# First attention: the values of the last four slots of a group weighed on ScalarE

## The diff under test

In the first attention VectorE weighs only the values of slots 0 to 3 of a group. Those of slots 4 to 7 are weighed on ScalarE, right behind the exponential that makes the weights: one multiplication for each slot and head, 32 a group, each over 128 partitions and 32 elements, in place, with its scale read from the 128 weights in memory. A new semaphore, raised after slots 5 and 7, tells TensorE when slots 4 and 5, and 6 and 7, can be summed. ScalarE waits for its own exponential first. The second weighing on VectorE raises the old semaphore by three, so that its count stays as it was.

```diff
@@ sums_of (TensorE)
             for s in slots:
-                if s % 2 == 0:
+                if dot and s in (4, 6):
+                    pe.wait_ge(act_msg, 4 * (j - lo) + 2 * h + s // 2 - 1)
+                elif s % 2 == 0:
                     pe.wait_ge(msg_ready, now(j - shift_j, 4 * h + s // 2, 8))
@@ on_scalar
                 nc.scalar.activation(ends[:, :, :, DH], sh(shift[h]), ACT.Exp).then_inc(weight_ready, 1)
+                if dot:
+                    act.wait_ge(weight_ready, now(i, h))
+                    for s in range(4, GROUP):
+                        for d in range(HEADS):
+                            ins = nc.scalar.mul(ends[:, s, d, 0:DH], ends[:, s, d, 0:DH], ends[:, s, d, DH:])
+                        if s % 2:
+                            ins.then_inc(act_msg, 1)
                 if more:
                     if not dot:
                         source_scores(act, *more)
                     widen(act, *more)
@@ weigh_values (VectorE)
             nc.vector.tensor_tensor(val, val, pair[:, :, :, DH:].to_broadcast([P, 2, HEADS, DH]),
-                                    ALU.mult).then_inc(msg_ready, 1)
+                                    ALU.mult).then_inc(msg_ready, 3 if dot and q == 1 else 1)
@@ dot_on_vector
                 weigh_values(dve, j, h, 1)
-                weigh_values(dve, j, h, 2)
                 add(dve, j, h, 0, tiles)
                 if more:
                     multiply_keys(dve, *more, 2)
-                weigh_values(dve, j, h, 3)
                 add(dve, j, h, 1, tiles)
```

More of the change, by code:

```diff
@@ L709, in build @@
     shifted, weight_ready, msg_ready = sem("shifted"), sem("weight_ready"), sem("msg_ready")
+    act_msg = sem("act_msg")
     mark_ready, kept, halves_set = sem("mark_ready"), sem("kept"), sem("halves_set")
```

## What the kernel has to compute

```python
q = (x @ Wq + bq).reshape(n, HEADS, DIM_OUT)
k = (x @ Wk + bk).reshape(n, HEADS, DIM_OUT)
v = (x @ Wv + bv).reshape(n, HEADS, DIM_OUT)
scores = jnp.einsum('ehd,ehd->eh', q[src], k[dst]) / jnp.sqrt(jnp.asarray(DIM_OUT, dtype=x.dtype))
m = jax.ops.segment_max(scores, dst, num_segments=n)
e = jnp.exp(scores - m[dst])
z = jax.ops.segment_sum(e, dst, num_segments=n)
p = e / jnp.maximum(z[dst], 1e-16)
out = jax.ops.segment_sum(v[src] * p[:, :, None], dst, num_segments=n)
```

## Where the time went without the edit

| What | Value |
| --- | --- |
| time, median of 3 runs (lowest to highest) | 9194.31 us (9184.31 to 9197.78) |
| the profiled execution's own time, and its span | 9186.35 us, 9184.6 us |
| busy over the span: PE, DVE, ACT, POOL | 6307.1 (69%), 5566.8 (61%), 1641.3 (18%), 4490.8 (49%) us |
| L1062, the score reduction: 110 times, first and last start | 617.0 us, 2506.6 us; 2280 ns each |
| window 1000 to 1400 us: PE, DVE, ACT, POOL busy | 310.32, 324.50, 89.20, 185.87 us |
| the same window: granted TensorE clock | 0.75 |
| L693, the sums of the first two slots of a group (4 instructions), at 1012.32 and at 1029.25 us | 1.13 us, 2.10 us |

### Profiler output for the unedited kernel

The page is one execution under the profiler, slowest core; times in us unless marked ns, Lnnn a source line. Parts: engine busy times, 40 slices in busy tenths (PEclk is TensorE's granted clock), DMA queues, the critical chain, the costliest instruction groups (busy, mean ns, idle before and its releaser), DMA issues. The chain is left out here.

```text
span 9184.6 us, 94632 instructions
## 1 busy us (share of the span) xinstructions
PE 6307.1 (69%) x24717; PEld 3695.0 (40%) x24717; DVE 5566.8 (61%) x13040; ACT 1641.3 (18%) x5142; POOL 4490.8 (49%) x4606
## 2 busy tenths in 40 slices
PE   1587777777736666677877799866666566666664
PEld 1245555555523333344444444433333344444442
DVE  8778888888874655543433344433333666666667
ACT  0122222222210000000000055300000333333331
POOL 0014444444446667766666511366666244444440
PEclk9987777777768888888888899877777877777777
DMA  0355545554443333343333444433333533333334
GB/s 7 102 174 140 141 136 141 139 140 137 124 143 89 90 89 90 91 108 118 116 114 114 115 159 163 136 91 92 92 92 91 130 88 85 87 88 86 86 88 96
DMA packets 446242, 1012.45 MB, mean 110 GB/s; under 512 B 98363, under 2 KB 213607, under 8 KB 439072
## 3 DMA queue, kind: packets, MB, share of 16 engines
q0 software_dynamic: 240960, 702.53, 29.0%
q1 hardware_dynamic: 204768, 303.99, 10.1%
HBM read 845.66 MB, written 160.28 MB: 110 GB/s over the span
## 5 line engine op out<-in xcount | busy, mean ns | idle before, releaser
L693 PE MATMUL psum<-rows,oh 128*128 128x257 f32 (+2 forms) x8800 | 3276.2, 477 | 1646.7 <-issue 1073.7
L693 PEld LDWEIGHTS psum<-rows,oh 128*128 128x128 f32 x8800 | 1773.6, 229 | 2949.5 <-issue 2712.5
L700 DVE TENSOR_TENSOR acc<-acc,psum 128x264 f32 (+2 forms) x3520 | 1490.6, 423 | 1575.9 <-PE psum L693 789.0
L672 POOL DMA_INDIRECT rows<-qv_tab,src_i x880 | 875.1, 994 | 1594.6 <-PE psum L693 827.0
L672 POOL DMA_INDIRECT rows<-xh_tab,src_i x880 | 833.0, 947 | 1005.1 <-PE psum L693 656.2
L789 PE MATMUL psum<-ident,ones 128*128 128x512 bf16 x3069 | 1278.4, 447 | 0.0
L672 POOL DMA_INDIRECT rows<-h_tab,src_i x880 | 889.7, 1011 | 430.9 <-issue 238.4
L672 POOL DMA_INDIRECT rows<-h_tab,wts x880 | 873.1, 992 | 431.3 <-issue 240.8
L672 POOL DMA_INDIRECT rows<-hw_tab,rel_i x880 | 868.9, 987 | 410.9 <-issue 240.2
L700 DVE TENSOR_TENSOR kh<-kh,psum 128x257 f32 x880 | 371.6, 422 | 785.5 <-PE psum L693 420.4
L849 PE MATMUL psum<-kh,oht 128*128 x1760 | 680.4, 526 | 1.6 <-issue 1.6
(11 more groups left out here) (331 smaller groups left out, 7328.6 us busy)
## 6 DMA issues: line engine op xcount, KB each, us to landing
wts<-hots SPq DMA_DIRECT2D x220, 256.0 KB
hw_tab<-acc SPq DMA_DIRECT2D x50, 1024.0 KB, 4.1
part_tab<-rows SPq DMA_DIRECT2D x50, 512.0 KB
rows<-part_tab SPq DMA_DIRECT2D x50, 512.0 KB, 5.4
hots<-oh SPq DMA_DIRECT2D x74, 256.0 KB, 2.8
rows<-qv_tab,src_i POOLq DMA_INDIRECT x880
rows<-h_tab,src_i POOLq DMA_INDIRECT x880
rows<-h_tab,wts POOLq DMA_INDIRECT x880
```

What stands on the lines that cost most here:

```text
L672: nc.gpsimd.indirect_dma_start(rows[:, b, 0:width], None, table, bass.IndirectOffsetOnAxis(index, 0)).then_inc(ring[b], 16)
L693: nc.tensor.matmul(psum[:, banks[b % len(banks)], 0:width], oh[:, b // GROUP, b % GROUP], rows[:, b, at:at + width], start=True, stop=True ...
L700: nc.vector.tensor_tensor(to, to, psum[:, banks[b % len(banks)], 0:width], ALU.add).then_inc(acc_done, 1)
```

## Expected

VectorE was taken to set the pace in the first attention, in a ring with TensorE. A win of 0.6 us less 0.1 us for touches, 0.5 us times 110, is 55 us: 9140 us, range 9070 to 9250.

## On the chip

Run time went up by 0.99%.

| | time, us | range, runs |
| --- | --- | --- |
| before | 9188.65 | 9184.31 to 9197.78, 6 |
| after | 9281.77 | 9262.42 to 9294.86, 6 |

The ratio is 1.0099, with a 95% interval of 1.0086 to 1.0112: about 93 us slower, where about 50 us faster was forecast. The profiled execution took 9292.17 us, with a span of 9290.3 us. The score reduction starts 110 times, from 617.8 to 2604.4 us, so a group now takes (2604.4 - 617.8) / 109 = 18.23 us against 17.34 before. That is 0.89 us for each of 109 steps, 97 us of the 106 us between the two profiled executions (9292.17 and 9186.35 us): the loss lies in the first attention.

The account below looks back on a forecast made before the run.

Parts of the forecast that it names:

- ScalarE makes 32 operations in 6.7 us, 0.21 us from start to start: On ScalarE behind the exponential of each group: 32 small multiplications start 0.21 us apart, 6.7 us together.
- Weighed by 1018.4, the last sums done near 1019.5, just where the score reduction ends: In one traced group, ScalarE's four slots are weighed at 1018.4, TensorE's last sums end near 1019.5, the score reduction about 1019.4.
- ScalarE's work costs 0.1 us a group: ScalarE's added work just fits in each group; 0.1 us is taken off the 0.6 us win for small touches.
- casts and marks of ScalarE that come later: ScalarE's work behind the multiplications, about 1.7 us, ends near 1020.1, before the next turned one-hots need it.
- VectorE's shorter list wins 0.6 us a group, some 66 us: Two weighings of 0.685 us leave VectorE in each of 110 groups; of the 1.37 us some 0.6 us is won.
- the weighing ahead of the third product with the keys gives nothing: VectorE's third product starts at 1014.45, just after its keys end on TensorE at 1014.32, so removing that weighing wins nothing.
- the 0.8 us expected at the fourth product: VectorE's fourth product starts at 1016.99, its keys end at 1016.07, so 0.8 to 0.9 us can be won.
- The lower clock: At 1.2 GHz the first two slots' sums take 2.10 instead of 1.13 us, TensorE binds sooner, win only 0.4 us.
- The strongest way to slower: Each ScalarE operation takes 0.25 us, 8.0 us in all, holding last sums 1.3 us late: 9250 us; slower in all 0.27.

## Review

### Why the prediction was wrong

It said 9140 us and it was 9281.77: the wrong direction. The main cause: the 32 small multiplications a group slow the kernel by being on ScalarE at all, whether or not anything waits for them, by about 1.1%, while the two weighings taken off VectorE gave back 0.1%. The prediction had the first at 0.1 us a group and the second at 0.6. Point by point, steps first named as the prediction put them:

- **ScalarE makes 32 operations in 6.7 us, 0.21 us from start to start.** Right: 6.89 us, 307 ns each and 0.215 us apart. The Trainium skill, "ScalarE: Activation LUTs", section "What ACT_TABLE_LOAD costs", gives figures from which one with one pointer operand is estimated at 306 ns and the distance at 213 ns; by that, this trace agrees.
- **Weighed by 1018.4, the last sums done near 1019.5, just where the score reduction ends.** Roughly right. That is 7.2 us from the exponential's start to the weighed slots; in one group of the trace after it took 7.24 (1015.63 to 1022.87), the last sums ended 0.2 us after the reduction, and the turn of the scores stood right behind them. This fit was taken as what decides ScalarE's cost, and it does not: the next point is the step that failed.
- **ScalarE's work costs 0.1 us a group.** Wrong, and the main cause of the outcome: it costs 0.9. With 32 multiplications a group on spare columns, no other engine waiting for them and all weighing still on VectorE, the kernel took 9277.33 us, 1.11% more than before. With them, TensorE's signals for two of its results, the one-hots and the running maxima that it turns (transposes), come some 3 us after the recorded ends of the turns; VectorE's wait for the maxima rose from 0.24 to 2.76 us a group in the kernel after. The loss follows the number of small instructions, not ScalarE's busy time: 32 multiplications with a scale from memory (6.9 us a group) cost 1.11% and 32 by a constant (5.2 us) 1.07%, 56 by a constant (6.9 us) 1.68%, six long casts (6.3 us) 0.09%, which is within the noise. The one touch that the prediction did name, casts and marks of ScalarE that come later, is small: with them held back and no multiplication added the kernel took 0.18% more, 17 us.
- **VectorE's shorter list wins 0.6 us a group, some 66 us.** Also wrong. With the last four slots not weighed at all and no work on ScalarE the time was 0.9991 of before (0.9981 to 1.0001), 8 us. VectorE did shed 1.3 us a group (14.07 to 12.8, read from 1000 to 1400 us). The waits for the key products took back 0.94 us of it (0.82 to 1.76) and those for the best scores 0.36 (1.24 to 1.60). One reading held: the weighing ahead of the third product with the keys gives nothing, as the wait there rose by 0.69 us, one weighing's time (0.69 to 1.38 us a group, 1000 to 2400 us). The other failed: of the 0.8 us expected at the fourth product little reached the time, though VectorE waited there only 0.12 us more. The prediction held the rest of the group fixed, and it did not stay so: TensorE has its own order of work, and the best scores and smaller waits took back the rest. The lower clock, which the prediction blamed for a smaller win, is not the reason: the wait at the third product rose from 0.23 to 1.02 us where its keys ran at full clock (1.03 us for two slots) and from 1.44 to 2.03 where they ran at the lower one (1.9 us).
- **The strongest way to slower was 0.25 us an operation, for 9250 us.** The time came near it by luck: the operations took 0.215 us, and the cost was there without any hold on the sums.

TensorE's clock is not the reason for the loss: from 1000 to 1400 us it was granted 0.81 of its full 2.4 GHz on average after the change against 0.75 before, and 0.77 with the 32 multiplications on spare columns.

What stays open is what holds TensorE's signals back. It is not one result's turn: with the one-hots turned earlier, ahead of the last sums, the turned scores came late in their place (2.06 us a group) and the kernel took 0.53% more than before. Loading of ScalarE's code does not explain it. The packets of one instruction queue (q14) over the whole run rose from 303 to 330 with the change, but the turned one-hots came as late without a packet of that queue since the turn before as with one: 2.6 us (41 groups) and 2.9 us (67 groups) after the recorded end in the kernel after, 2.5 us (37 groups) and 2.5 us (70 groups) with the 32 multiplications on spare columns. The number of instructions that start goes along with it only in part. Of all engines together 94 start in the 8 us before the recorded end of the turn in the kernel before, and 140 in the late groups of the kernel after, but 118 in its 15 groups in time; with six long casts the turn came late in 31 of 108 groups, which have 111. So a crowd of starts is argued as the cause, not shown, and it cannot be all of it. Whether the signals compete with each other or with the recording of the instructions no run here can tell apart.

The two parts of the change add up: VectorE's gives 8 us (-1 to 17), ScalarE's costs 102 (86 to 118), which makes 94, and 93 was measured. The price of one instruction is less sure. With slots 4 and 5 weighed on ScalarE by 16 multiplications, and one weighing off VectorE, the time was 0.9999 of before, though half of 102 us less half of 8 would have shown; no run had 16 multiplications alone.

### What to carry to other kernels

An engine with idle time is not a free place for many small instructions: 3520 of them cost about 100 us here though nothing waited for them, while about the same busy time in 660 long ones cost 8 us, within the noise. So price work that moves to an idle engine by its count too, and try it first on spare memory with no consumer. And where two engines take turns on the path, time taken off one is first checked against the waits for the other over a whole period, by leaving the work out: here that gave 8 us, which would have ended the matter.

### What was not expected of the hardware

- TensorE's semaphores can rise 3.0 to 3.5 us after the end that the profile records for the instruction, in the kernel after in 94 of 109 groups for the turned one-hots; the sign of it is an idle reader released by "remote".
- Extra small instructions on ScalarE cost the kernel 25 to 29 ns each for 32 and 56 a group, and TensorE's signals come late with them, with a scale from memory or a constant alike.
- The late signals were there before in small form: the wait for the best scores, 1.24 us a group, of which "remote" ended part (10.9 of 28.6 us in 23 groups). In the kernels with more instructions on ScalarE it shrinks (0.37 after) and others, earlier in the group, grow.
